# Reordered scores, weight products and last turn ahead of the iteration of a small vision transformer

## The edit

- The scores of the last tile but one stand ahead of the turn of the last tile in TensorE's order.
- The three parts of `weights_less_last` come in passes 2, 4 and 5 instead of 2, 3 and 4; ScalarE's copies of them move likewise.
- The turn of the last tile's A stands behind the first square of the iteration instead of ahead of it. TensorE has seven streams in front of the iteration; other streams are fewer or go to another bank, and the first Gram product gets one.
- VectorE reduces the turned peak ahead of the spread of the last A.
- The softmax multiplies by a column `wc` that is the same for every row, corrects the sum by one small instruction, and joins the last two products in one instruction with the row's factor as a scalar.

```diff
--- before.py
+++ after.py
@@ -124,6 +124,7 @@
         powarg = sb("powarg", [RMAX, TILES, 2])
         rstd = sb("rstd", [RMAX, TILES, 2])
         exponent = sb("exponent", [RMAX, 2])
+        wc = sb("wc", [RMAX, ROWS])
         zero = sb("zero", [RMAX, HEADS])
         warm = sb("warm", [RMAX, 2])
         xc = sb("xc", [RMAX, TILES, 2, D])
@@ -283,6 +284,7 @@
         fills = [("exponent", exponent[:], -0.5), ("xnT", xnT[:], 0.0),
                  ("units", units[:, :, 0, :], 0.0), ("units", units[:, :, HEADS + 1, :], 0.0),
                  ("peaks", peaks[:], 0.0), ("ones1", ones1[:], 1.0 / S), ("zero", zero[:], 0.0),
+                 ("wc", wc[:], 1.0), ("wc", wc[:, 0:1], PADS ** 0.5),
                  ("bd", bd[:, 0:TILES - 1, :, :, RMAX:], 0.0), ("bd", bd[:, TILES - 1, :, :, R[-1]:], 0.0),
                  ("b2", b2[:], 0.0), ("pickT", pickT[:], 0.0), ("pickTb", pickTb[:], 0.0),
                  ("zn", zn[:, :, :, D - 1:D], 1.0), 
@@ -496,8 +498,12 @@
                 if s == 0:
                     nc.scalar.copy(onehot[:, :, :], ident[:, 0:EXPERTS][:, :, None].broadcast_to([128, EXPERTS, HIDDEN])
                                    ).then_inc(onehot_ready, 1)
-                if 2 <= s < TILES:
-                    weights_out(s - 2)
+                if s == 2:
+                    weights_out(0)
+                elif s + 1 == TILES:
+                    weights_out(1)
+                elif s == TILES:
+                    weights_out(2)
                 if s >= 2:
                     turned_a(s - 2)
             spread_a(TILES - 1)
@@ -706,14 +712,17 @@
             def softmax(t):
                 r = slice(0, R[t])
                 p = t % 2
-                wcol = const("wcol", R[t])[:, None, :].broadcast_to([R[t], HEADS, ROWS])
-                wsym = const("wsym", R[t])[:, None, :].broadcast_to([R[t], HEADS, ROWS])
+                shape = [R[t], HEADS, ROWS]
+                if t == 0:
+                    dve.wait_ge(pool_setup, filled("wc"))
                 dve.wait_ge(e_ready, t + 1)
-                own(tt(e[r, p], e[r, p], wcol, ALU.mult))
+                own(tt(e[r, p], e[r, p], wc[r, None, :].broadcast_to(shape), ALU.mult))
                 own(nc.vector.tensor_reduce(z[r, p, :], e[r, p], AX, ALU.add))
+
+                own(stt(z[r, p, :], e[r, p, :, 0], PADS ** 0.5 - 1.0, z[r, p, :], ALU.mult, ALU.add))
                 own(nc.vector.reciprocal(rz[r, p, :], z[r, p, :]))
-                own(tt(e[r, p], e[r, p], rz[r, p, :, None].broadcast_to([R[t], HEADS, ROWS]), ALU.mult))
-                tt(a[r, t], e[r, p], wsym, ALU.mult).then_inc(a_ready, 1)
+                stt(a[r, t], e[r, p], const("wsym", R[t])[:, 1:2], rz[r, p, :, None].broadcast_to(shape), ALU.mult, ALU.mult
+                    ).then_inc(a_ready, 1)
 
             def parts_of_a(t):
                 r = slice(0, R[t])
@@ -767,9 +776,9 @@
             column_peaks([TILES - 1], BLOCKS[-1])
             nc.vector.tensor_reduce(peak[:, :], peaks[:, :], AX, ALU.max).then_inc(peak_ready, 1)
             parts_of_a(TILES - 1)
-            spread_a(TILES - 1)
             dve.wait_ge(peakT_done, 1)
             nc.vector.tensor_reduce(peak1[:, :], bank(B_PEAK, 1, PER_TILE), AX, ALU.max).then_inc(peak1_ready, 1)
+            spread_a(TILES - 1)
             dve.wait_ge(peakb_done, 1)
             nc.vector.reciprocal(rscale[:, :], bank(B_PEAK, RMAX, 1)).then_inc(scale_ready, 1)
 
@@ -1032,7 +1041,7 @@
                 if t >= 1:
                     pe.wait_ge(score_ready, t)
                 if t >= 2:
-                    pe.wait_ge(wz_ready, t - 1)
+                    pe.wait_ge(wz_ready, 1 if t < TILES - 1 else 2)
                 for j in range(4):
                     rows = slice(DH * j, DH * j + DH)
                     out = ps[0:R[t], B_SCORE + j, :].rearrange("p (c n) -> p c n", c=2)[:, :, 0:R[t]]
@@ -1061,7 +1070,7 @@
                 pe.wait_ge(xnT_ready, min(t + 3, TILES))
                 if t == 0:
                     pe.wait_ge(times_ready, 3)
-                stream((0, 1, 3, 7, 0)[t], B_TURN)
+                stream((1, 1, 3, 7, 0)[t], B_TURN)
                 pe.wait_ge(abd_ready, t + 1)
                 pe.wait_ge(abd_act_ready, t + 1)
                 for k in range(HEADS):
@@ -1097,7 +1106,9 @@
                 if part == 0:
                     pe.wait_ge(w1_loaded, 16)
                     pe.wait_ge(less_ready, 2)
-                pe.wait_ge(score_ready, part + 2)
+                pe.wait_ge(score_ready, (2, TILES - 1, TILES)[part])
+                if part >= 1:
+                    pe.wait_ge(wz_ready, part)
                 w1 = col65["w1"][0] + part * EXPERTS // 2 * HIDDEN
                 if part < 2:
                     last = mm(ps[half(part), B_FREE, 0:EXPERTS // 2 * HIDDEN], less[:, :],
@@ -1125,36 +1136,35 @@
                     embed(s + 1)
                 if s == 2:
                     project_v(0)
-                if s < TILES:
+                if s + 1 < TILES:
                     turn(s)
                 scores(s - 1)
+                if s + 1 == TILES:
+                    turn(s)
                 project_v(s - 1)
                 columns(s - 2)
                 gram(s - 2)
                 if s < TILES:
                     project_k_q(s)
-                if s + 1 == TILES:
-                    pe.wait_ge(score_ready, s)
-                    stream(3, B_FREE)
-                if s < TILES:
-                    weights_less_last(s - 2)
-                else:
-                    pe.wait_ge(score_ready, TILES)
-                    stream(3, B_FREE)
+                if s == 2:
+                    weights_less_last(0)
+                elif s + 1 == TILES:
+                    weights_less_last(1)
+                elif s == TILES:
+                    weights_less_last(2)
+                    stream(2, B_SCORE + 2)
                     columns(TILES - 1)
-                    stream(2, B_FREE)
+                    stream(2, B_SCORE + 2)
                 turn_a(s - 2)
-            stream(3, B_FREE)
+            stream(2, B_SCORE + 2)
             pe.wait_ge(peak_ready, 1)
             nc.tensor.transpose(bank(B_PEAK, 1, PER_TILE), peak[:, :], ident[0:PER_TILE, 0:PER_TILE]
                                 ).then_inc(peakT_done, 1)
-            stream(2, B_FREE)
+            stream(2, B_SCORE + 2)
             pe.wait_ge(peak1_ready, 1)
             mm(bank(B_PEAK, RMAX, 1), ones1[:, :], peak1[:, :], start=True, stop=True).then_inc(peakb_done, 1)
             gram(TILES - 1)
-            stream(2, B_FREE)
-            turn_a(TILES - 1)
-            stream(2, B_FREE)
+            stream(7, B_SCORE + 2)
             pe.wait_ge(v_ready, TILES)
             pe.wait_ge(pool_setup, filled("qbd"))
 
@@ -1210,6 +1220,8 @@
             pe.wait_ge(units_ready, len(UNITS))
             for t in range(TILES):
                 first_square(t, t + 1, True)
+                if t == 0:
+                    turn_a(TILES - 1)
             for t in range(TILES):
                 second_square(t, t + 1, 2)
             with pe.Fori(1, ITERS - 1) as it:
```

## What the kernel has to compute

```python
h = tokens(x)                                  # 32 x 16 x 64
xn = layernorm(h)                              # the attention normalises it once more, and pads
attn2 = softmax(q_l @ k_l.T)                   # per image and head, 128 x 128 (17 x 17 with weighted pads)
z = attn2.T / (max column sum * max row sum)   # one maximum over all images and heads
for _ in range(6):
    az = attn2 @ z
    z = 0.25 * z @ (13*I - az @ (15*I - az @ (7*I - az)))
out = attn1 @ z @ (attn3 @ v) + conv(v)        # then w_out; added to h
out = h + out
result = out + experts(layernorm(out))         # two of eight experts for each row
```

## Baseline

| | us |
|---|---|
| median of 3 timed runs | 141.62 (140.82 to 142.82) |
| profiled execution, its own time | 141.91 |
| span of the profiled execution | 139.9 |
| PE busy | 129.3 (92%) |
| DVE busy | 116.6 (83%) |
| ACT busy | 102.3 (73%) |
| POOL busy | 18.8 (13%) |

### Profiler output for the unedited kernel

One profiled execution on the slowest core, in us unless ns is written; L12 is line 12 of the kernel. 1 busy time (PEld: TensorE's weight loads), 2 busy tenths in 40 slices (PEclk: granted clock), 3 DMA queues, 4 the chain that ended last, 5 costly groups with the idle time before them and its releaser, 6 DMA issues.

```text
span 139.9 us, 7056 instructions
## 1 busy us (share of the span) xinstructions
PE 129.3 (92%) x3007; PEld 109.2 (78%) x3007; DVE 116.6 (83%) x314; ACT 102.3 (73%) x303; POOL 18.8 (13%) x44
## 2 busy tenths in 40 slices
PE   5998989989996999989899999999998999999983
PEld 2566857746544999989899999999996776688762
DVE  0167898779986999999899999999999988988651
ACT  1735565776877999998899999999987936633430
POOL 7347250840000000000000000000000132011000
PEclk9999996899999599999999999999999999999999
DMA  4997000000000000000000000000000000000000
GB/s 130 360 317 173 5 0 0 7 2 5 0 0 5 5 5 0 5 5 5 0 0 5 0 0 0 0 0 0 5 5 0 7 5 0 2 5 9 9 9 18
DMA packets 3364, 3.86 MB, mean 28 GB/s; under 512 B 1999, under 2 KB 2255, under 8 KB 3344
## 3 DMA queue, kind: packets, MB, share of 16 engines
q1 hardware_dynamic: 2914, 2.96, 7.1%
q10 hardware_dynamic: 430, 0.60, 1.4%
HBM read 3.43 MB, written 0.14 MB: 26 GB/s over the span
## 4 chain that ended last, share of the span: by engine, by line
PE 50%; DVE 35%; ACT 7%; issue 5%; POOL 0%; DVEq 0%; ACTq 0%; POOLq 0%
PE ps L1186 13%; DVE qbd L269 10%; DVE bd L269 9%; PE ps L983 4%; DVE x L788 4%; PE ps L1093 3%; DVE q L798 3%; PE ps L1295 3%; PE ps L1087 2%; DVE score L697 2%; PE ps L1316 2%; PE ps L1334 2%; ACT bd L425 2%; PE ps L1103 1%; PE ps L1171 1%
## 5 line engine op out<-in xcount | busy, mean ns | idle before, releaser
L425 ACT ACTIVATE bd<-x,cst 119x272 f16<-119x272 f16 (+1 forms) x63 | 30.6, 531 | 0.8 <-DVE x L788 0.5
L1186 PE MATMUL ps<-q,qbd 119*128 119x34 f16 (+1 forms) x960 | 29.3, 178 | 0.5 <-issue 0.5
L269 DVE TENSOR_TENSOR bd<-x,blocks 119x1360 f16<-119x1360 f16 (+1 forms) x35 | 29.3, 838 | 0.2
L1186 PEld LDWEIGHTS ps<-q,qbd 119*128 119x128 f16 (+1 forms) x960 | 27.6, 96 | 0.7 <-issue 0.7
L1186 PE MATMUL ps<-x,bd 119*128 119x34 f16 (+1 forms) x960 | 27.9, 180 | 0.0
L1186 PEld LDWEIGHTS ps<-x,bd 119*128 119x128 f16 (+1 forms) x960 | 27.4, 97 | 0.0
L425 ACT ACTIVATE qbd<-q,cst 119x272 f16<-119x272 f16 (+1 forms) x54 | 26.5, 538 | 0.0
L269 DVE TENSOR_TENSOR qbd<-q,blocks 119x1360 f16<-119x1360 f16 (+1 forms) x30 | 24.9, 833 | 0.0
L366 POOL TENSOR_TENSOR rstd<-powarg,exponent 119x1 f32<-119x1 f32 (+1 forms) x5 | 3.8, 753 | 94.1 <-DVE powarg L874 94.1
L1171 PE MATMUL ps<-units,times 119*128 119x170 f16 (+1 forms) x60 | 14.2, 237 | 0.3 <-issue 0.3
L1087 PE MATMUL ps<-times 128*128 128x384 f16 x49 | 10.8, 327 | 0.0
(11 more groups left out here) (146 smaller groups left out, 253.4 us busy)
## 6 DMA issues: line engine op xcount, KB each, us to landing
x_sb<-x_l_dram SPq DMA_DIRECT2D x4, 357.0 KB, 5.9
p<-p_dram SPq DMA_DIRECT2D x1, 320.0 KB, 7.0
cst<-cst_dram ACTq DMA_DIRECT2D x1, 303.5 KB, 4.0
p<-p_dram SPq DMA_DIRECT2D x1, 262.0 KB
p<-p_dram ACTq DMA_DIRECT2D x2, 128.5 KB, 6.2
p<-p_dram SPq DMA_DIRECT2D x1, 256.0 KB, 5.9
x_sb<-x_l_dram SPq DMA_DIRECT2D x1, 204.0 KB, 7.4
p<-p_dram SPq DMA_DIRECT2D x1, 192.0 KB, 2.6
```

Source lines behind the costliest of these rows:

```text
L269: return engine_tt(dst[r, t, :, :, 0:n * ROWS].rearrange("p s h (g c) -> p (s h) g c", c=ROWS), src[r, t].rearrange("p s h c -> p (s h) c" ...
L425: last = nc.scalar.activation(dst[r, t, :, :, ROWS * g:ROWS * g + ROWS].rearrange("p s h c -> p (s h) c"), src[r, t].rearrange("p s h c -> ...
L1186: last = mm(out, spread_parts[r, t, i, k, :], parts[r, t, :, k, :], start=False, stop=(k == HEADS - 1 and i + j == 2))
```

## A guess before measuring

Small handoffs between TensorE, VectorE and ScalarE were taken to bound the first 46 of 140 us, ahead of a gapless TensorE loop. Terms 0.6 + 0.4 + 0.3 + 0.2 = 1.5 us off 141.62 gave 140.1 us, range 138.5 to 141.9.

## Measured

Change in run time: +1.8%.

The changed kernel took 144.06 us (median of 6 runs, 143.14 to 145.25). The kernel before took 142.38 us beside it (median of 6, 140.82 to 152.29). The ratio is 1.0185, with a 95% interval of 1.013 to 1.024. The forecast was 140.1 us. Times are medians of all runs, but the ratios leave out each run that was over 1.5% longer than the fastest of its kernel.

A forecast was written before the change was run, and what follows sets the result against it.

The forecast's parts named there:

- the clock as a gain of 0.5 us: Streams fill TensorE's idle time: perhaps 0.3 us ahead of the iteration, and half of up to 0.4 us at the first Gram product.
- the move of the turn of the last A behind the first square as a gain of 0.4 us: Start of the iteration: the turn still costs TensorE 0.56 us behind the square, but its wait goes, about 0.4 us gained.
- The earlier passes gain 0.2 us by the moved weight product.: Third pass loses a product (1.07 us) and copy (0.58 us); last scores now wait for the pair, leaving 0.2 us.
- The softmax saves 0.1 us.: In the softmax, a product of 0.30 us goes and a small one estimated at 0.2 us comes: 0.1 us.
- The last peak ahead of the spread saves 0.3 us, as the spread then delays the reciprocal.: Last peak no longer waits behind a 0.61 us spread, which then delays the reciprocal, so 0.3 us counts.
- TensorE runs without a gap in the loop, so what the loop's start gains, the end gains.: Loop behind the first 46 of 140 us: gapless on TensorE, so a gain at its start should reach the end.
- The strongest way to the other side, 142.5 us.: Second weight product and copy delay last scores beyond earlier gains; fewer last-pass streams lower the clock longer before the loop: 142.5 us.

## Afterwards

### Why the prediction was wrong

The forecast was 140.1 us with a range of 138.5 to 141.9; the kernel took 144.06, 1.85% more than before (interval 1.3% to 2.4%). A repeat had 0.96% more (from 0.2% less to 2.1% more). The traces show two losses that the prediction did not have, of 2.06 and 0.66 us.

**The main cause: TensorE's clock fell in a new place, where streams stand in order ahead of work that others wait for.** The prediction counted the clock as a gain of 0.5 us: seven streams ahead of the iteration and one in the first Gram product would hold it up in the two stretches where it was low before. What it went by in front of the iteration is in the trace of the kernel before: TensorE was busy for 0.09 us of the window of 44 to 45 us, the clock was 1.00 up to 46 us and 0.53 in the window behind, the fifth square took 0.97 us where the clock was 1.00 again, and VectorE's spreads started 1.20 or 1.21 us apart.

```profile
44.00:45.00 1.00, 0.09 (x4) 0.10 (x5) 0.97 (x3) 1.00 (x4) 0.00 (x0) 1.00 0.00 0
45.00:46.00 1.00, 1.00 (x28) 0.87 (x28) 1.00 (x2) 1.00 (x4) 0.00 (x0) 1.00 0.00 0
...
50.00:54.00 4.00, 4.00 (x146) 4.00 (x143) 4.00 (x9) 4.00 (x14) 0.00 (x0) 1.00 0.02 4
```
```profile
43.75 0.91 DVE L269 TENSOR_TENSOR bd<-x,blocks 119x1360 f16<-119x1360 f16 x1
...
44.96 0.91 DVE L269 TENSOR_TENSOR bd<-x,blocks 119x1360 f16<-119x1360 f16 x1
...
46.16 0.91 DVE L269 TENSOR_TENSOR bd<-x,blocks 119x1360 f16<-119x1360 f16 x1
...
47.37 0.91 DVE L269 TENSOR_TENSOR bd<-x,blocks 119x1360 f16<-119x1360 f16 x1
...
50.62 0.97 PE L1186 MATMUL ps<-x,bd 68*128 68x34 f16 x32
```

That streams in the idle time keep the clock up was the author's estimate. In the changed kernel it did hold, at 24 to 26 us (1.00 instead of 0.61) and at 46 to 47 us (1.00 instead of 0.53), and the first squares took 0.97 and 0.96 us; in its repeat the clock was 0.50 at 24 to 26 us, with the same stream ahead, and 0.50 at 44 to 46 us, where the same seven streams took 2.40 us. VectorE's spreads did not become the limit: the first three squares of the changed kernel started 1.41 and 1.69 us apart, the third behind a spread of ScalarE, and with the copy moved 1.40 and 1.00 us apart. In the changed kernel the clock fell from 34 to 41 us instead, behind a gap of 0.85 us in TensorE's work, where seven other streams took 2.42 instead of 1.31 us, with the last column sums and the peak behind them. The sum had no new place for the clock to fall. What that cost is shown by a trace with the same head (first scores read at 13.62 us, 13.59 in the changed kernel) in which three more streams filled the gap: the clock stayed at 1.00, the streams took 1.31 us, and the reciprocal of the peak came at 42.00 instead of 44.06 us, 2.06 us sooner. The kernel with the gap filled was at 0.9997 of the kernel before (0.994 to 1.005).

The rest of the change does pay where the clock holds. From the first scores to the first second square of the iteration the kernel before took 38.66 us, with two low stretches, and the changed kernel 39.00 and 38.94 us in two traces. Without a low clock it took 37.06 us with the gap filled, and 36.47 us with the weight products, the last turn of inputs and the streams back in their former passes. So by one trace of each the forecast gain of 1.5 us is there without low stretches, and with them it is gone.

The low stretch of the changed kernel followed an idle one of 0.85 us, and in the trace with this one filled it was gone; but with the former order TensorE was busy for 1.32 of 2 us and the clock stayed at 1.00, so the size of one gap did not tell. In the repeat the low stretches lay elsewhere, in front of the iteration among other places, and with the gap filled and the turn put back the traced run had one from 29 to 33 us. With the gap filled the mean clock was higher in half of the runs only: five of ten timed runs with the gap filled had a mean clock of 0.987 or 0.988 and five 0.976, while all ten of the changed kernel had 0.976 or 0.964.

**The second: the last turn moved in TensorE's order only, and ScalarE's copy of it kept its place ahead of inputs of the iteration.** The prediction counted the move of the turn of the last A behind the first square as a gain of 0.4 us for TensorE, and left ScalarE's order out. In ScalarE's order the copy of the turned A stands behind the second input's spread, and the first part of the fourth input and the spread of the third stand behind this copy. In the trace of the changed kernel the copy waited 0.48 us, and TensorE's third square waited 0.53 us for the third spread. In the repeat, where the clock was low in front of the loop, the copy waited 1.88 us, but the third square 0.52 us. With the copy moved behind the fifth input, one number, the square did not wait, and from the reciprocal of the peak to the first second square 7.87 us passed instead of 8.53, both at the full clock: the copy cost 0.66 us. Where the clock was low in front of the loop, this stretch took 8.82 to 9.08 us with the turn ahead, and 9.92 and 10.04 us with the turn behind and seven streams in place of four, which took 2.40 us at the low level instead of 1.30. So against the kernel before the move alone gives back 0.3 us (8.82 to 8.53) where it comes with the full clock, and costs 1.0 us where the clock falls there.

**What stays open.** The timed ratios do not divide the 1.85% between the two. Each of these gave a ratio whose interval holds 1: the gap filled (0.9997), the order of the passes back (0.9962, 0.990 to 1.003, with the copy left where it was), the turn back (1.0033, 0.998 to 1.008), the copy moved (0.9973, 0.990 to 1.005, with a low clock from 35 to 42 us in its trace), and the gap filled with the turn back (0.9951, 0.989 to 1.002). The kernel before with the turn moved and seven streams in place of four was at 1.0119 (1.002 to 1.022), and with a single stream added at 1.0136 (1.005 to 1.022), though this one's trace shows a gain there. Of the 2.0 us between the traces of the two kernels, 0.82 lie ahead of the first scores, where the head differs as much between executions of the same code, and 0.83 at the start of the loop. No run isolates either.

The other steps, by traces without a low clock between the first scores and the reciprocal:

- *The earlier passes gain 0.2 us by the moved weight product.* Wrong in sign. With the order put back this stretch took 27.93 us, with the moved order and the gap filled 28.38 us: by one trace of each, which also differ in their streams, the move costs 0.45 us. The last scores wait for the copy of the product, which now stands just ahead of them (0.27 us with the gap filled). The prediction saw that wait and undersized it.
- *The softmax saves 0.1 us.* About right: from its first product to the first part of A it took 1.50 us for the fourth tile, and 1.57 us before. The new small instruction took 0.17 us, the estimate was 0.2.
- *The last peak ahead of the spread saves 0.3 us, as the spread then delays the reciprocal.* The gain was twice that: from the peak to its reciprocal the changed kernel took 1.17 us (42.89 to 44.06), the kernel before 1.77 us (40.84 to 42.61), 0.60 us less. The spread hardly delays the reciprocal, which began at 44.06 us: the broadcast of the peak, which it needs, ended at 43.98 us.
- *TensorE runs without a gap in the loop, so what the loop's start gains, the end gains.* Not borne out. From the first second square to the mixed product the traces took 53.96 to 56.18 us with the same instructions, a spread as large as the forecast gain. In the changed kernel this stretch was 0.83 us longer than in the kernel before. All of it lies in three starts of unit products, 1.27, 1.69 and 2.01 us behind the start before them where the kernel before has 0.88, 1.52 and 1.73 us. At the same three places the run with the turn back has 0.88, 1.01 and 1.06 us, and no run isolates a cause.
- *The strongest way to the other side, 142.5 us.* It named both a delay of the last scores and a fall of the clock for longer in front of the loop. Both came in part: the scores' delay, and a fall, but from 34 us and behind a gap in the fourth pass, not through fewer streams in the last one. It did not name the copy, and its time was 1.6 us too low.

### What to carry to other kernels

When an instruction moves in one engine's queue, find its consumer in the other engine's queue and read what stands behind that consumer: here one copy of 0.38 us, left in place, held TensorE up and cost 0.66 us. Where streams are put in to hold the clock up, check that they are harmless at half speed, since here the low stretch landed on seven streams in order ahead of needed work, and they took 2.42 us instead of 1.31. Compare traces from mark to mark, and with more than one execution, when a gain of one per cent is at stake: the head alone differed by up to 3.7 us between executions, and one added stream measured 1.4% slower while its trace showed 1.2 us gained.

### What the runs showed of the hardware

The head's spread was not foreseen. The same twelve matmuls of the second embedding, with the granted clock given as 1.00 in both windows, took 1.43 us in the kernel before and 2.51 us in the run with the turn back. That is a factor of 1.76; the seven streams had one of 1.85 between the two levels (1.31 and 2.42 us):

```profile
6.93 1.43 PE L983 MATMUL ps<-p,x_sb 128*119 128x64 f32 x12
```
```profile
8.34 2.51 PE L992 MATMUL ps<-p,x_sb 128*119 128x64 f32 x12
```

So early in this kernel the matmuls' durations show a difference that the clock's row does not; that it is the low level is likely by the factor, and not shown. These twelve matmuls differ by 1.08 us between the two executions; how much of the spread of the first scores, from 12.8 to 16.5 us, comes of this no run shows.

At the first return to the loop's top the starts of two unit products lay 2.01 us apart in the changed kernel, and 1.04 us at the second return; the kernel before had 1.73 and 1.04 us, the run with the turn back 1.06 and 1.04 us. Between 55 and 75 us the traces put 0.8 us of TensorE's waits down to "issue" in the kernel before, 1.3 us in the changed kernel and none in the run with the turn back. What these waits are, no run here isolates.
